# Experts' first product turned, weights loaded for each tile, indirect DMAs one at a time

**Profiler page.** The page is one execution under the profiler, slowest core; times in us unless marked ns, Lnnn a source line. Parts: engine busy times, 40 slices in busy tenths (PEclk is TensorE's granted clock), DMA queues, the critical chain, the costliest instruction groups (busy, mean ns, idle before and its releaser), DMA issues.

```text
span 689.2 us, 12898 instructions
## 1 busy us (share of the span) xinstructions
PE 576.2 (84%) x4502; PEld 388.0 (56%) x4502; DVE 467.1 (68%) x1155; ACT 338.9 (49%) x654; POOL 222.2 (32%) x224
## 2 busy tenths in 40 slices
PE   3586999999888859979988799488988999897775
PEld 1343666665654438868966566245655666445544
DVE  4689778759984625764556567957876878565981
ACT  2021767656666625435535132346656666764221
POOL 6411010222234322360454025622021102234784
PEclk9999999999999989999999899979999999999987
DMA  8527796856321131122224004203103110000001
GB/s 258 139 60 174 171 242 148 170 128 112 82 58 40 44 105 32 52 76 62 82 70 112 12 29 122 63 25 94 26 25 96 40 35 27 14 14 1 15 17 30
DMA packets 51294, 53.43 MB, mean 78 GB/s; under 512 B 6975, under 2 KB 44081, under 8 KB 51201
## 3 DMA queue, kind: packets, MB, share of 16 engines
q1 hardware_dynamic: 49185, 48.42, 27.7%
q0 software_dynamic: 2048, 4.20, 2.2%
HBM read 33.56 MB, written 21.10 MB: 79 GB/s over the span
## 4 chain that ended last, share of the span: by engine, by line
PE 37%; DVE 15%; POOL 5%; issue 4%; ACT 3%; DMA 1%; SPq 1%; POOLq 0%; DVEq 0%; ACTq 0%
PE ps L632 5%; PE ps L1251 4%; DVE mx L828 4%; PE ps L613 4%; PE ps L589 4%; PE ps L1535 2%; PE ps L658 2%; PE ps L1239 2%; PE ps L592 1%; ACT pT L715 1%; PE ps L1230 1%; DVE xn L1145 1%; PE ps L616 1%; DVE x L1326 1%; PE ps L1232 1%
## 5 line engine op out<-in xcount | busy, mean ns | idle before, releaser
L828 DVE TENSOR_REDUCE mx<-ps 128x2 f32<-128x1024 f32 (+2 forms) x192 | 196.1, 1041 | 65.1 <-PE ps L592 64.2
L715 ACT ACTIVATE pT<-ps 128x512 f32<-128x512 f32 x320 | 182.9, 596 | 53.7 <-PE ps L616 50.2
L592 PE MATMUL ps<-mask_qk,identb 128*128 128x128 bf16 (+2 forms) x352 | 87.3, 248 | 0.0
L616 PE MATMUL ps<-mask_kq,identb 128*128 128x128 bf16 (+1 forms) x320 | 81.1, 254 | 0.0
L632 PE MATMUL ps<-pT,vA 128*32 128x512 f32 (+3 forms) x1024 | 77.0, 435 | 1.4 <-ACT pT L715 1.4
L613 PE MATMUL ps<-stB,kA 128*128 128x512 bf16 (+3 forms) x256 | 61.5, 306 | 11.3 <-ACT pT L715 10.7
L613 PE MATMUL ps<-stB 128*128 128x512 bf16 (+3 forms) x256 | 60.9, 304 | 5.9 <-ACT pT L715 4.4
L589 PE MATMUL ps<-kA,stA 128*128 128x512 bf16 (+3 forms) x256 | 57.6, 307 | 9.5 <-DVE mx L828 8.4
L589 PE MATMUL ps<-stA 128*128 128x512 bf16 (+3 forms) x256 | 57.8, 307 | 8.3 <-DVE mx L828 4.6
L1275 ACT ACTIVATE pT<-ps 128x512 f32<-128x512 f32 x46 | 27.4, 596 | 61.7 <-PE ps L1233 61.6
L632 PEld LDWEIGHTS ps<-pT,vA 128*32 128x32 f32 x1024 | 40.1, 109 | 31.3 <-issue 20.1
(11 more groups left out here) (300 smaller groups left out, 1114.0 us busy)
## 6 DMA issues: line engine op xcount, KB each, us to landing
stA<-stack_scratch SPq DMA_DIRECT2D x48, 192.0 KB, 3.4
stB<-stack_scratch SPq DMA_DIRECT2D x48, 192.0 KB, 4.1
stack_scratch<-part SPq DMA_DIRECT2D x12, 384.0 KB, 3.2
stack_scratch<-part SPq DMA_DIRECT2D x12, 256.0 KB, 3.2
pairs_scratch<-b1r SPq DMA_DIRECT2D x46, 64.0 KB
pT<-pairs_scratch SPq DMA_DIRECT2D x46, 64.0 KB, 2.0
outs_scratch<-pT SPq DMA_DIRECT2D x46, 64.0 KB, 1.5
w_lo<-w_scratch SPq DMA_DIRECT2D x8, 256.0 KB, 4.0
```

Source lines behind the costliest of these rows:

```text
L592: last = pe.matmul(diagonal, identb[:], mask_qk[:].unsqueeze(1).broadcast_to([P, per, P]), start=False, stop=True)
L616: last = pe.matmul(blocks, identb[:], mask_kq[:].unsqueeze(1).broadcast_to(blocks.shape), start=False, stop=True)
L715: act.activation(dst_, src, ACT.Exp, scale=SCALE).then_inc(a["ex"], 1)
L828: nc.vector.tensor_reduce(mx[:, g % 2, qb, heads[0]:heads[0] + nh], src, AX.X, ALU.max).then_inc(a["maxd"], 1)
```

**Timings so far.**

| what | value |
|---|---|
| median of 3 (lowest, highest) | 690.49 us (690.02, 691.26) |
| profiled execution, its span | 690.95 us, 689.2 us |
| granted TensorE clock, mean | 0.967 |
| TensorE, VectorE, ScalarE, GpSimd busy | 84%, 68%, 49%, 32% |
| first turn of a tile (XTT) on the chain | 254.57 us |
| read of the first tile of the second half, on the chain | 322.16 us, 1.95 us long |
| last second product (Y) | 418.9 us |

**Reference program.**

```python
# routing: distances to E=8 centroids, TOP_K=2, softmax over the two -> comb
h = gelu(einsum('bnd,edf->bnef', x, W1) + b1)      # D=128, F=512, E=8
y = einsum('bnef,efd->bned', h, W2) + b2
out = einsum('bne,bned->bnd', comb, y)
```

**Patch.** The first product is turned: a tile's weights are the stationary operand and the turned tokens stream, in plain float32, so its output already has the hidden channels on the partitions. The turn back (HT) and the split of tokens and weights fall away; the bias becomes the gelu's per-partition bias, made once for each half (BIAS). W1 is no longer kept in SBUF: a DMA loads the 256 KB of each tile into one of five buffers, addressed by the tile's expert. Each scatter and each gather first waits until the one before it has landed. The routing of batches 1 to 3, the scatters, gathers, the combination and the start of the second attention are put at other, hand-picked places; the turn of a tile runs one tile further ahead for most tiles.

```diff
-                link(v, v.tensor_copy(x_hi[:, n % 2, :], turned))
-                v.tensor_tensor(x_lo[:, n % 2, :], turned, x_hi[:, n % 2, :].bitcast(F32),
-                                ALU.subtract).then_inc(M["xsplit"], 1)
+                v.tensor_copy(x_t[:, n % XT_, :], turned(n)).then_inc(M["xT"], 1)
...
-                pe.matmul(bank, x_hi[:, n % 2, :], whi, start=True, stop=False)
-                pe.matmul(bank, x_hi[:, n % 2, :], wlo, start=False, stop=False)
-                pe.matmul(bank, x_lo[:, n % 2, :], whi, start=False, stop=False)
-                pe.matmul(bank, hot[:, hf, k:k + 1].broadcast_to([P, P]), b1r[:], start=False, stop=True).then_inc(M["h"], 1)
-            elif name == "HT":
-                for c in range(FC):
-                    last = pe.transpose(ps[:, ST_BANK[0], c * P:(c + 1) * P], h_sb[:, n % 2, c * P:(c + 1) * P], ident[:])
+                pe.wait_ge(ld_h[n % WR], 16 * (n // WR + 1))
                 for c in range(FC):
+                    last = pe.matmul(ps[:, S_BANK[1] + n % 2, c * P:(c + 1) * P], wr[:, n % WR, c * P:(c + 1) * P],
+                                     x_t[:, n % XT_, :], start=True, stop=True)
...
-                act.activation(h_sb[:, n % 2, :], ps[:, S_BANK[1] + n % 2, :], ACT.Gelu).then_inc(M["ge"], 1)
-                act.activation(hT[:, n % 2, :], ps[:, ST_BANK[0], :], ACT.Copy).then_inc(M["hT"], 1)
+                for c in range(FC):
+                    ins = act.activation(hT[:, n % 2, c * P:(c + 1) * P], ps[:, S_BANK[1] + n % 2, c * P:(c + 1) * P], ACT.Gelu,
+                                         bias=b1T[:, hf, c, k:k + 1])
...
+                at = sp.value_load(tid_i[0:1, hf, k:k + 1], min_val=0, max_val=(E - 1) * F)
+                quarters = w1.rearrange("e d (q r) -> (e d q) r", q=FC)
+                sp.dma_start(wr[:, n % WR, :], quarters[bass.ds(at, F), :].rearrange("(d q) r -> d (q r)", q=FC)).then_inc(ld_h[n % WR], 16)
...
-                    g_.indirect_dma_start(xs_d[hf], at, xe[hf][:, row, :], None).then_inc(scat, 16)
+                    if b or t or k:
+                        pool.wait_ge(scat[1 - k], 16 * (b * NB + t + k))
+                    g_.indirect_dma_start(xs_d[hf], at, xe[hf][:, row, :], None).then_inc(scat[k], 16)
...
-                    g_.indirect_dma_start(yg[hf][k][:, row, :], None, ys_d[hf], at).then_inc(ld_yg[b % 2], 16)
+                    if b or t or k:
+                        pool.wait_ge(ld_yg[1 - k], 16 * (b * NB + t + k))
+                    g_.indirect_dma_start(yg[hf][k][:, row, :], None, ys_d[hf], at).then_inc(ld_yg[k], 16)
...
     for m in range(2 * NB):
-        put(9 + m * 5 // 8, pairs("SCAT", 2, m, 9 + m * 5 // 8))
-        put(14 + m * 3 // 4, pairs("SCAT", 3, m, 14 + m * 3 // 4))
+        put(6 + m, pairs("SCAT", 2, m, 1))
+        put(14 + m // 2, pairs("SCAT", 3, m, 1))
...
     for m in range(2 * NB):
-        put(at + m // 2, pairs("GATH", 0, m, at + m // 2))
-        put(at + 4 + m * 3 // 4, pairs("GATH", 1, m, at + 4 + m * 3 // 4))
+        put(at, pairs("GATH", 0, m, at))
+        put(at + 7, pairs("GATH", 1, m, at + 7))
```

More of the change, by code:

```diff
@@ L53 @@
 NTL = 2 * TH + E - 1
-XG, YB = 4, 3
+XG, YB, XT_, WR = 4, 3, 4, 5
 I = 352
@@ L164, in experts_order @@
     last = HALVES * NTL
-    for k in range(-2, last + 1):
+    for k in range(-2, last):
         o = []
@@ L168, in experts_order @@
             o += [("XG", n, 0, 0) for n in range(XG)]
+            o += [("W", n, 0, 0) for n in range(WR - 1)]
+        elif k + WR < last:
+            o.append(("W", k + WR, 0, 0))
         if k + 2 < last:
-            o += [("REG", k + 2, 0, 0), ("XTT", k + 2, 0, 0)]
+            o.append(("REG", k + 2, 0, 0))
+        o += [("XTT", n, 0, 0) for n in range(last) if k == max(n - 2 - (2 <= n % NTL), -2)]
         if 0 <= k + 1 < last:
             o.append(("H", k + 1, 0, 0))
[L173 to L176, removed]
+        if k >= 0:
+            o.append(("Y", k, 0, 0))
         n = k + 2 + XG
@@ L226, in fp4_order, with placed @@
     return o + rest(m) + [("DA", n // pairs, n % pairs, 0) for n in (m - 1, m)]
+def placed(main, blocks):
+    o = []
+    for i, step in enumerate(main):
+        o += blocks.get(i, []) + [step]
+    return o
 def merged(one, two):
@@ L258, in network_order @@
     scatter, gather = ([[("M", *pairs(n, b, m)) for m in range(2 * NB)] for b in range(B)] for n in ("SCAT", "GATH"))
-    weights = [("SETUP", "WS", e, 0, 0) for e in range(E)]
     zeros = [("SETUP", "FILL", n, 0, 0) for n in range(HALVES * NTL)]
@@ L263, in network_order, with routing @@
     last, rest3 = upto(of("A0", steps0[3]), ("A0", "S", 3, 3, 0))
-    o += merged(merged(rest[1:] + last, route[0]), merged(weights, zeros[NTL:]))
+    o += merged(merged(rest[1:] + last, route[0]), zeros[NTL:])
+    def routing(b, *names):
+        return of("M", [(n, b, 0, 0) for n in names])
     o += merged(rest3, route[1][:3] + scatter[0][:2])
-    late = 5 * len(steps0[B]) // 8
-    o += merged(of("A0", steps0[B][:late]), merged(route[1][3:], scatter[0][2:]))
-    o += merged(of("A0", steps0[B][late:]) + of("A0", steps0[B + 1]), route[2][:2] + scatter[1]) + setup("LOADX", "LOADF")
+    main = steps0[B]
+    value, output = [main.index(("PV", B - 1, g, 0)) for g in range(3)], main.index(("WO", B - 2, 0, 0))
+    blocks = {0: routing(1, "XH", "SQ"), 2: scatter[0][2:3], 5: routing(1, "DOT", "R0"), 7: scatter[0][3:4], 8: routing(1, "R1", "RA", "RB"),
+              10: scatter[0][4:5], 12: routing(1, "R2", "R3"), 14: scatter[0][5:6], 17: scatter[0][6:], 18: routing(1, "R4", "CNT"),
+              output + 1: routing(1, "RANK", "POS"), value[1]: scatter[1][:2] + routing(2, "LN", "NORM"), value[1] + 3: scatter[1][2:5],
+              value[2] - 2: routing(2, "XT"), value[2] + 1: scatter[1][5:7] + routing(2, "XH", "SQ"), value[2] + 4: scatter[1][7:],
+              value[2] + 6: routing(2, "DOT", "R0"), value[2] + 8: routing(2, "R1", "RA", "RB")}
+    o += placed(of("A0", main), blocks)
     rounds = [of("M", r) for r in experts_order()]
+    sent = rounds[0][:XG + WR - 1] + of("M", [("BIAS", 1, 0, 0)])
+    pv, ot, ont, wo = of("A0", steps0[B + 1])
+    o += sent + setup("LOADX") + [pv, ot] + rounds[0][XG + WR - 1:] + [ont] + routing(2, "R2", "R3") + rounds[1] + [wo]
     quant = [[("SETUP", n, c, 0, 0)] for c in range(3) for n in ("QW", "QV", "TW")]
@@ L277, in put @@
         with_round[r] += of("M", steps)
[L279 to L283, removed]
+    for r, b, names in ((2, 3, ("LN",)), (2, 2, ("R4", "CNT")), (3, 3, ("NORM",)), (3, 2, ("RANK",)), (4, 3, ("XT",)), (4, 2, ("POS",)),
+                        (5, 3, ("XH", "SQ")), (6, 3, ("DOT", "R0")), (7, 3, ("R1", "RA", "RB")), (8, 3, ("R2", "R3")), (10, 3, ("R4", "CNT")),
+                        (11, 3, ("RANK",)), (12, 3, ("POS",))):
+        put(r, *((n, b, 0, 0) for n in names))
@@ L284, in network_order @@
+    with_round[4] += setup("LOADF")
     for m in range(2 * NB):
-        put(9 + m * 5 // 8, pairs("SCAT", 2, m, 9 + m * 5 // 8))
-        put(14 + m * 3 // 4, pairs("SCAT", 3, m, 14 + m * 3 // 4))
+        put(6 + m, pairs("SCAT", 2, m, 1))
+        put(14 + m // 2, pairs("SCAT", 3, m, 1))
+    put(20, ("BIAS", 3, 0, 0))
     for m, step in enumerate(quant):
-        with_round[16 + 2 * m] += step
-    at = NTL + 3
+        with_round[14 + 2 * m] += step
+    at = NTL + 2
     for m in range(2 * NB):
-        put(at + m // 2, pairs("GATH", 0, m, at + m // 2))
-        put(at + 4 + m * 3 // 4, pairs("GATH", 1, m, at + 4 + m * 3 // 4))
@@ L293, in network_order @@
[L293 to L296, removed]
+        put(at, pairs("GATH", 0, m, at))
+        put(at + 7, pairs("GATH", 1, m, at + 7))
+    for t, r in enumerate((4, 6, 7, 9)):
+        put(at + r, ("COMB", 0, t, 0))
@@ L297, in network_order @@
+    for r, names in enumerate((("LN",), ("NORM",), ("XT",), ("Q",), ("QS", "QH"), ("K", "QM"), ("KS", "SPLITQ"), ("KH", "LOADA"), ("KM", "V"))):
+        with_round[at + 9 + r] += of("A1", [step for n in names for step in first1 if step[:2] == (n, 0)])
+    for t, r in enumerate((14, 15, 16, 17)):
         put(at + r, ("COMB", 1, t, 0))
-    for r, n in ((12, "LN"), (13, "NORM")):
+    for r, n in ((17, "LN"), (18, "NORM")):
         with_round[at + r] += of("A1", [(n, 1, 0, 0)])
-    o += flat(rounds[r] + with_round[r] for r in range(at + 14))
+    o += flat(rounds[r] + with_round[r] for r in range(2, at + 19))
@@ L304, in network_order @@
     s0 = [step for step in steps1[0] if step not in moved]
-    o += merged(flat(rounds[at + 14:]), of("A1", s0[:early]))
-    o += of("A1", s0[early:early + 2]) + gather[2] + of("A1", s0[early + 2:])
+    o += merged(flat(rounds[at + 19:]), of("A1", s0[:early]))
+    o += of("A1", s0[early:early + 2]) + merged(of("A1", s0[early + 2:]), gather[2])
     added = {("S", 1, 0, u): of("M", [("COMB", 2, t, 0)]) for t, u in enumerate((0, 1, 2, 3))}
@@ L311, in network_order @@
```

(147 more changed lines are left out.)

**After the run.** Run time went up by 8.1%.

The changed kernel takes 747.31 us (median of 10, 744.52 to 753.79) beside 691.49 us of the kernel before on the same chips: ratio 1.081, 95% interval 1.078 to 1.085, slower by 56 us. The profiled execution took 742.22 us, its span is 740.5 us, and the mean granted clock fell from 0.967 to 0.919.

What follows compares the result with a forecast made beforehand. The prediction took TensorE to set the experts' pace between 264 and 419 us, with serial indirect DMAs working against the gain. It summed 690.5 - 12 - 3 = 675.5 us and expected 676 us, between 659 and 698.

Steps and rivals of the forecast that it cites:

- The turned product: Experts on TensorE: without the four turns, first product at 0.89 us, a tile about 2.0 us; 46 tiles up to 20 us less.
- The price of one serial indirect DMA: Scatters with one in flight: 0.96 us descriptor work and 2.23 us landing, about 3.5 us each instead of every 1.26 us.
- The first half keeps its length: First half of the experts: sixteen scatters 56 us after some 9 us of rounds, about 68 us with the read, as before.
- I take 12 us from the second half: Second half: 12 us less; gathers delay the second attention's start, but fewer products stand between its scores.
- 3 us: Stretch before the experts, TensorE busy 15.80 of 24 us: batch 1's routing comes earlier, gaining 3 us.
- The named way to slower: 256 KB weight loads per tile crowd scatters and gathers to 5 us each, adding 24 us, near 699 us; slower overall 0.23.

**Why the prediction was wrong.**

The forecast was 676 us, faster; the kernel takes 747.31 us. The main cause is that every scatter and gather waits for the one before it to land. Without these waits, and with all else of the change, the kernel takes 676.3 us; the waits cost 71 us, and the rest of the change gains 16 us (676.3 against 692.19 us of the kernel before in the same comparison). That 676.3 us is also the forecast figure is chance, for the forecast counted the waits in.

- **The turned product: right.** A tile was put at 2.0 us instead of 2.5, with the first product at the 0.89 us of the second. It measures 1.99 us, and the product 0.89 us. From the first to the last turn of the first half's 23 tiles it takes 52.2 us (256.26 to 308.44) instead of 66.7 (254.57 to 321.24). The 16 us that the change gains without the waits are of that size, but no run separates the product from the new order and the loads of weights.
- **The price of one serial indirect DMA: near in size, by luck.** It was put at about 3.5 us, from 0.96 us of descriptor work and 2.23 us of landing. In the kernel before, the row of the landing starts at 245.35 us, and so does the scatter that it belongs to (`245.35 0.96 POOL L1479 DMA_INDIRECT pairs_scratch<-w_sb,pos_i  x1 [0.30 <-issue]`). The 2.23 us thus hold the 0.96 us already, and with the 0.30 us before the next scatter the rows gave some 2.5 us. In the changed kernel the scatters of batch 1 do start every 2.50 us. The 16 scatters of batches 2 and 3 start on average every 3.53 us (276.63 to 329.63 us in 15 steps), for reasons that were not in the price: 2.97 us even with no weights moving, and 3.9 us while weights are loaded.
- **"The first half keeps its length": too good.** The sum let the scatters begin 9 us after the first tile. They begin 20 us after it (first turn of a tile at 256.26, first scatter at 276.63), since the routing of batch 2 must first run through VectorE, ScalarE and GpSimd between the tiles. From the first turn to the read of the second half's first tile it takes 76 us (to 331.93) instead of 68. And the length of the old half was the wrong measure: without any of the waits the last scatter starts at 300.22 us instead of 329.63, and taking the waits from the scatters too, once the gathers are free, is worth 25 us.
- **"I take 12 us from the second half": the step that failed.** From the read of the second half's first tile to the end the kernel before took 367.0 us (322.16 to 689.2) and the changed one 408.6 us (331.93 to 740.5): 42 us more, not 12 less. The price of 3.5 us was applied to the scatters and not to the gathers; those of batches 0 and 1 alone take 55 us (343.42 to 398.3), and 16 more follow for batches 2 and 3. They were seen as a delay that fewer products would pay for. What was missing is that GpSimd works its list in order and that the second attention needs GpSimd too: the norm's reciprocal root stands behind the gathers and came at 398.66 us instead of 351.95. VectorE stood 24.0 us in the wait for it, and with it the copies of tokens for the experts; TensorE stood 25.95 us. With the waits taken from the gathers alone the kernel takes 701.26 us: 46 of the 71 us are theirs.
- **"3 us" from the stretch ahead of the experts: not seen.** TensorE was busy 20.98 of 24 us there instead of 15.80, but the first turn of a tile came at 256.26 us instead of 254.57, and without the waits at 255.30.
- **The named way to slower, crowding by the weights' loads: a minor part.** Scatters start every 3.9 us while weights are loaded (276.63 to 311.74 us in 9 steps) and every 2.98 us later (6 steps), so crowding can lengthen the scatters by some 8 us. The gathers of batches 0 and 1 start every 3.6 us, and every 3.2 us in the kernel before with the waits added, which loads no weights then. But the kernel before with the waits added takes 760.01 us, 68 us more than without them. The cause is the waits, with or without the loads.

The order of the steps is not the cause either (in the new order without the waits the kernel takes 676.3 us), and the one other order tried does not undo the loss: with the norm put ahead of the second eight gathers the kernel takes 739.49 us, 8 us less, and the next GpSimd step of the second attention is then the one that waits.

Not tried: the placement of the 16 gathers of batches 2 and 3, which on the changed kernel's trace hold the third norm in the same way (gathers from 462.45 us on, norm at 498.25); two or three indirect DMAs in flight instead of one; the turned product, the new order and the loads of weights each by itself.

**What to carry to other kernels.**

A wait for completion put on a queue's issuing engine is paid by everything that stands behind it in that engine's list. Count all instances (here 32 scatters and 32 gathers, not the 16 that were looked at), multiply by the full period from one start to the next, and look in the trace for what other work the engine holds; an engine that is 30% busy by the profile's page can be held by its waits for a whole stage. If a limit on transfers in flight is needed, a deeper window or another place for the critical small steps should be priced first.

**What the runs showed of the hardware.**

An indirect DMA of 128 rows of 512 B, issued only when the one before has landed, took in steady runs of them 2.50 us per scatter of batch 1, 2.97 us per scatter of batches 2 and 3 and 2.7 to 3.3 us per gather, with no weights moving; back to back it is 1.25 to 1.26 us. In the kernel before with the waits added, a scatter has landed 2.22 to 2.24 us after its instruction starts, which holds GpSimd's own 0.96 us; the next one starts 0.26 us after that in batch 1 and some 0.75 us after it in batches 2 and 3. Why these differ, no run shows. The Trainium skill, page "DMA: Bandwidth & Descriptors", section "Anatomy of one DMA — SWDGE (gpsimd) path", gives a fixed cost of about 2.0 us for a DMA that GpSimd issues, most of it the confirmation that the last byte has landed. The 2.22 to 2.24 us to landing are near that; the time to the next start comes on top.

The pauses also cost clock. In the stretch with the held norm (380 to 419 us) the mean granted clock is 0.68, so part of it was granted at 1.2 GHz (0.5) and part at 2.4 GHz; between the same times it was 0.91 in the kernel before. The eight passes of a second product take 1.91 us at 369.95 us, in a stretch of halting work, and 1.06 us at 290.43 us, in steady work. So part of the 71 us is slower products after the pauses; the runs don't separate this part.
